# Combine of one group of images interleaved with attention of the next in a vision-tower kernel

### What does this kernel compute?

```python
h = edge(x); h = concat([cls_tok, h])                 # 16 x 257 x 256
h = h + attn(layernorm(h))                            # one head, q k^T masked by tril, softmax, v
y = rmsnorm(layernorm(h)) * gamma
logits   = einsum('bnd,esd->bnes', y, slot_norm)      # 8 experts x 128 slots
dispatch = softmax(logits, over n)
combine  = softmax(logits, over e and s)
slots = einsum('bnd,bnes->besd', y, dispatch)
eo    = gelu(slots @ w1 + b1) @ w2 + b2               # hidden 1024, per expert
out   = h + einsum('bmd,bnm->bnd', eo, combine)
```

### Which lines change?

The combine of a group and the attention of the next become one stage, `attention(g, prev)`, in which each engine goes through both in one fixed order: a piece of the one, a piece of the other. The two share the eight banks: the two halves of a combine product and its transposed result take turns in bank 7, the cT transposes of images 1 to 3 in banks 5 and 6, and the attention output of images 0 to 2 shares bank 2 with the values. In this stage cT has one buffer instead of two. The mask of an image now stands ahead of the low half of the transposed probabilities of the image before it on VectorE, and the exponentials ahead of the combine copies on ScalarE. The jump to the head of the loop moves behind the attention's last output. The first group's attention and the last group's combine keep the old order. Each image slot of the output store has a semaphore of its own. The core of the diff (PSUM banks; TensorE; ScalarE; VectorE):

```diff
...
-        _, cT_hi0, cT_hi1, cT_lo1, oT, fcls, _, cT_lo0 = phase(
-            ("next_x", [P, 2, R * D + 2 * C * NT], f32),
-            ("cT_hi0", [P, E, NT], f32r), ("cT_hi1", [P, E, NT], f32r), ("cT_lo1", [P, E, NT], f32r),
-            ("oT", [P, 2, C, NT], f32), ("fcls", [G, D], f32), ("gap", [P, 696], f32), ("cT_lo0", [P, E, NT], f32r))
+        _, cT_hi0, _, cT_lo0 = phase(
+            ("next_x", [P, 2, R * D + 2 * C * NT], f32), ("cT_hi0", [P, E, NT], f32r),
+            ("next_g", [P, 6112], f32), ("cT_lo0", [P, E, NT], f32r))
+        cT_hi1, _, cT_lo1 = phase(
+            ("cT_hi1", [P, E, NT], f32r), ("hi_gap", [P, 3088], f32), ("cT_lo1", [P, E, NT], f32r))
         cT_hi, cT_lo = (cT_hi0, cT_hi1), (cT_lo0, cT_lo1)
 
         ps = ctx.enter_context(nc.psum_tensor("ps", [P, 8 * 512], f32))
 
         def bank(k, n=1):
             return ps[:, 512 * k:512 * (k + n)]
...
+        def xT_bank(b, comb):
+            return bank(0) if comb or b % 2 == 0 else bank(7)
+
+        def pT_bank(b, comb):
+            return bank(0) if comb and b < G - 1 else bank(5)
+
+        def av_bank(b, comb):
+            return bank(2) if comb and b < G - 1 else bank(6)
+
+        def cT_bank(b, k, attn):
+            return bank(5 + k % 2) if attn and b >= 1 else bank(k)
+
+        def outT_bank(c, attn):
+            return bank(7) if attn else bank(4 + c)
+
+        def fin_bank(attn):
+            return bank(7) if attn else bank(6)
...
+            def comb_cT(g, b, k, attn):
+                n = (g * G + b - 1) * E // 2
+                if attn and b == 1 and k >= 2 or attn and b >= 2:
+                    pe.wait_ge(cT_split, n + E // 2 + k - 1)
+                if not attn and b >= 1:
+                    pe.wait_ge(cT_split, n + k + 1)
                 for e in (2 * k, 2 * k + 1):
                     for r in range(R):
-                        m = transpose(bank(k)[:, e % 2 * NQ + r * P:e % 2 * NQ + (r + 1) * P],
+                        m = transpose(cT_bank(b, k, attn)[:, e % 2 * NQ + r * P:e % 2 * NQ + (r + 1) * P],
                                       cexp[:, b, r, e * P:(e + 1) * P])
                 m.then_inc(cT_ready, 1)
 
-            def comb_out(g, b):
-                n = g * G + b
-                pe.wait_ge(cT_split, (n + 1) * E // 2)
-                if b == 0:
-                    pe.wait_ge(ccls_copied, g * 2 + 1)
+            def comb_out(g, b, c, attn):
+                n, k = g * G + b, 0 if attn else b % 2
+                if c == 0:
+                    pe.wait_ge(cT_split, (n + 1) * E // 2)
+                if c == 0 and b == 0:
+                    pe.wait_ge(ccls_copied, g + 1)
                     pe.wait_ge(eo_split, (g + 1) * E - 1)
-                if b == 1:
-                    pe.wait_ge(ccls_copied, g * 2 + 2)
-                if b >= 1:
+                if c == 0 and b == 1 and not attn:
+                    pe.wait_ge(ccls_copied, g + 2)
+                if not attn and b >= 1:
                     pe.wait_ge(outT_copied, n * C)
-                for c in range(C):
-                    for e in range(E):
-                        if b == 0 and c == 0 and e == E - 1:
-                            pe.wait_ge(eo_split, (g + 1) * E)
-                        o = b * D + c * P
-                        m = mm3(bank(4 + c)[:, 0:NT], slot_hi[:, e, o:o + P], slot_lo[:, e, o:o + P],
-                                cT_hi[b % 2][:, e, :], cT_lo[b % 2][:, e, :], e == 0, e == E - 1)
-                    m.then_inc(outT_ready, 1)
...
+            def comb_fcls(g):
+                pe.wait_ge(fin_done, (g + 1) * G)
+                for c in range(C):
+                    m = transpose(bank(7)[0:G, c * P:(c + 1) * P], ocls[:, c, :])
+                m.then_inc(fcls_ready, 1)
+
+            def attention(g, prev):
+                comb = prev is not None
+                if comb:
+                    comb_out(prev, 0, 0, True)
+                attn_xT(g, 0, comb)
+                if comb:
+                    comb_out(prev, 0, 1, True)
+                else:
+                    attn_xT(g, 1, comb)
                 attn_g(g, 0)
-                attn_v(g, 0)
+                if comb:
+                    comb_cT(prev, 1, 0, True)
+                    comb_cT(prev, 1, 1, True)
+                attn_v(g, 0, comb)
+                if comb:
+                    comb_cT(prev, 1, 2, True)
+                    comb_cT(prev, 1, 3, True)
+                    comb_fin(prev, 0, True)
+                    attn_xT(g, 1, comb)
                 for b in range(G):
                     attn_scores(g, b)
+                    if comb and b < G - 1:
+                        comb_out(prev, b + 1, 0, True)
                     if b >= 1:
-                        attn_pT(g, b - 1)
+                        attn_pT(g, b - 1, comb)
                     if b < G - 1:
                         attn_g(g, b + 1)
+                    if comb and b < G - 1:
+                        comb_out(prev, b + 1, 1, True)
                     if b >= 1:
-                        attn_out(g, b - 1)
+                        attn_out(g, b - 1, comb)
+                    if comb and b < G - 2:
+                        comb_cT(prev, b + 2, 0, True)
+                        comb_cT(prev, b + 2, 1, True)
+                    if comb and b < G - 1:
+                        comb_fin(prev, b + 1, True)
                     if b < G - 1:
-                        attn_v(g, b + 1)
+                        attn_v(g, b + 1, comb)
+                    if comb and b < G - 2:
+                        comb_cT(prev, b + 2, 2, True)
+                        comb_cT(prev, b + 2, 3, True)
                     if b < G - 2:
-                        attn_xT(g, b + 2)
-
+                        attn_xT(g, b + 2, comb)
+                if comb:
+                    comb_fcls(prev)
                 disp_yT(g, 0)
-                attn_pT(g, G - 1)
+                attn_pT(g, G - 1, comb)
                 disp_logits(g, 0)
...
+            def attention(g, prev):
+                comb = prev is not None
+                root1(g)
+                if comb:
+                    comb_oT(prev, 0, 0, True)
+                attn_front(g, 0, comb)
+                if comb:
+                    comb_oT(prev, 0, 1, True)
+                else:
+                    attn_front(g, 1, comb)
+                attn_g(g, 0)
+                if comb:
+                    comb_cT(prev, 1, 0, True)
+                    comb_cT(prev, 1, 1, True)
+                attn_v(g, 0)
+                if comb:
+                    comb_cT(prev, 1, 2, True)
+                    comb_cT(prev, 1, 3, True)
+                    attn_front(g, 1, comb)
+                for b in range(G):
+                    if b == G - 1:
+                        attn_pT(g, b - 1, comb)
+                        attn_cls(g, b - 1)
+                        disp_sqrt(g, 0)
+                        attn_exp(g, b)
+                    else:
+                        if comb:
+                            attn_exp(g, b)
+                            comb_oT(prev, b + 1, 0, True)
+                        if b >= 1:
+                            attn_pT(g, b - 1, comb)
+                            attn_cls(g, b - 1)
+                        attn_g(g, b + 1)
+                        if comb:
+                            comb_oT(prev, b + 1, 1, True)
+                        else:
+                            attn_exp(g, b)
+                        if comb and b < G - 2:
+                            comb_cT(prev, b + 2, 0, True)
+                            comb_cT(prev, b + 2, 1, True)
+                        attn_v(g, b + 1)
+                        if comb and b < G - 2:
+                            comb_cT(prev, b + 2, 2, True)
+                            comb_cT(prev, b + 2, 3, True)
+                    if b < G - 2:
+                        attn_front(g, b + 2, comb)
+
+                disp_yT(g, 0)
+                attn_pT(g, G - 1, comb)
+                attn_cls(g, G - 1)
...
+            def attention(g, prev):
+                comb = prev is not None
+                first_tokens(g, None)
                 link = Link(attn_link, g * A_LINKS)
+                attn_front(g, 0, comb)
+                if not comb:
+                    attn_front(g, 1, comb)
                 attn_g(g, 0)
+                if comb:
+                    comb_rinv(prev)
+                    comb_cT(prev, 1, 0, True)
+                    comb_cT(prev, 1, 1, True)
                 attn_v(g, 0)
+                if comb:
+                    comb_cT(prev, 1, 2, True)
+                    comb_cT(prev, 1, 3, True)
+                    comb_fin(prev, 0, True)
+                    attn_front(g, 1, comb)
                 attn_xhat(g, 2, link)
                 for b in range(G):
                     if b >= 1:
                         attn_rinv(g, b - 1, link)
-                        attn_pT(g, b - 1)
+                    if b >= 1 and not comb:
```

(189 more changed lines are left out.)

111 lines of the change are left out of this document (50 added, 61 removed).

### Where does the old version spend its time?

The page is one execution under the profiler, slowest core; times in us unless marked ns, Lnnn a source line. Parts: engine busy times, 40 slices in busy tenths (PEclk is TensorE's granted clock), DMA queues, the critical chain, the costliest instruction groups (busy, mean ns, idle before and its releaser), DMA issues.

```text
span 1443.6 us, 25587 instructions
## 1 busy us (share of the span) xinstructions
PE 1312.7 (91%) x8205; PEld 1159.3 (80%) x8205; DVE 1003.4 (70%) x1919; ACT 829.1 (57%) x1659; POOL 392.9 (27%) x315
## 2 busy tenths in 40 slices
PE   5877989999988889999998798999999787999998
PEld 4766768888887668888898676888889676889888
DVE  6677867767837886777766796786784797443443
ACT  3146876556525776555544686566553587655552
POOL 0002125444102104445300212444410211544420
PEclk9989999999999999999999999999999999999999
DMA  4000024343100003434200002434400001333310
GB/s 154 22 1 1 1 83 136 102 127 117 48 32 1 1 30 123 127 111 134 88 16 18 1 1 88 139 102 129 127 28 30 1 1 44 110 94 98 98 38 30
DMA packets 90403, 94.99 MB, mean 66 GB/s; under 512 B 6804, under 2 KB 82120, under 8 KB 90312
## 3 DMA queue, kind: packets, MB, share of 16 engines
q1 hardware_dynamic: 90312, 93.90, 21.0%
HBM read 86.03 MB, written 4.21 MB: 63 GB/s over the span
## 4 chain that ended last, share of the span: by engine, by line
PE 73%; DVE 13%; ACT 8%; issue 4%; DMA 1%; SPq 1%; DVEq 0%; ACTq 0%
PE ps L493 23%; PE ps L495 22%; PE ps L494 21%; PE ps L498 6%; PE ps L512 2%; ACT dT L1035 1%; DVE tmx L1541 1%; DVE d_lo L1221 1%; ACT d_hi L866 1%; DVE cmx L1532 1%; DVE slot_lo L1572 1%; DVE dT L1557 1%; ACT cexp L1021 1%; DMA xrow<-in_x_dram 1%; DVE yT_lo L1221 1%
## 5 line engine op out<-in xcount | busy, mean ns | idle before, releaser
L493 PE MATMUL ps<-w_hi,hT_lo 128*128 128x256 f32 x1024 | 293.9, 287 | 3.3 <-DVE hT_lo L1221 2.3
L495 PE MATMUL ps<-w_hi,hT_hi 128*128 128x256 f32 x1024 | 289.6, 283 | 0.0
L494 PE MATMUL ps<-w_lo,hT_hi 128*128 128x256 f32 x1024 | 289.2, 282 | 0.0
L444 POOL TENSOR_TENSOR w_lo<-w_in,w_hi 128x512 fp32r<-128x512 f32 x128 | 164.9, 1290 | 295.2 <-ACT w_hi L866 295.2
L1063 ACT ACTIVATE ps<-ps,b1T 128x512 f32<-128x512 f32 x256 | 168.0, 656 | 126.1 <-PE ps L495 126.0
L1221 DVE TENSOR_TENSOR hT_lo<-ps,hT_hi 128x512 fp32r<-128x512 f32 x256 | 173.8, 686 | 86.1 <-ACT hT_hi L866 75.6
L449 POOL TENSOR_TENSOR w_lo<-w_in,w_hi 128x512 fp32r<-128x512 f32 x128 | 165.6, 1294 | 243.4 <-DVE w_hi L1586 243.4
L493 PEld LDWEIGHTS ps<-w_hi,hT_lo 128*128 128x128 f32 x1024 | 195.2, 191 | 27.9 <-DVE eo_f L1593 11.0
L493 PE MATMUL ps<-slot_hi,w_lo 128*128 (+1 forms) x512 | 204.7, 400 | 0.2
L495 PE MATMUL ps<-slot_hi,w_hi 128*128 (+1 forms) x512 | 203.0, 396 | 0.0
L494 PEld LDWEIGHTS ps<-w_lo,hT_hi 128*128 128x128 f32 x1024 | 195.4, 191 | 9.2
(11 more groups left out here) (279 smaller groups left out, 2802.4 us busy)
## 6 DMA issues: line engine op xcount, KB each, us to landing
w_in<-in_L_ffn_w_dram SPq DMA_DIRECT2D x256, 256.0 KB, 2.9
xrow<-in_x_dram SPq DMA_DIRECT2D x14, 768.0 KB, 5.0
b_b<-in_L_ffn_b_dram SPq DMA_DIRECT2D x32, 128.0 KB, 3.0
out_dram<-hres SPq DMA_DIRECT2D x16, 256.0 KB, 2.1
gray<-gray SPq DMA_DIRECT2D x28, 112.0 KB, 2.4
x_p<-in_x_dram SPq DMA_DIRECT2D x2, 768.0 KB, 4.9
sn_n<-n_L_ffn_slot_embeds_dram SPq DMA_DIRECT2D x1, 1024.0 KB, 9.3
gray<-gray SPq DMA_DIRECT2D x28, 15.0 KB, 2.2
```

Source lines behind the costliest of these rows:

```text
L444: nc.gpsimd.tensor_tensor(w1_lo[:, q, :, :], w1_in[:, q % 2, :, :], w1_hi[:, q, :, :].bitcast(f32), ALU.subtract).then_inc(w1_split, 1)
L493: nc.tensor.matmul(o, w_lo, x_hi, start=first, stop=False, skip_group_check=shared)
L494: nc.tensor.matmul(o, w_hi, x_lo, start=False, stop=False, skip_group_check=shared)
L495: return nc.tensor.matmul(o, w_hi, x_hi, start=False, stop=last, skip_group_check=shared)
```

### How fast was the old version?

| | |
|---|---|
| median of 3 runs | 1450.09 us (1445.42 to 1450.34) |
| the profiled execution: its time, its span | 1445.42 us, 1443.6 us |
| TensorE matmul busy, weight loads | 1312.7 us (91%), 1159.3 us (80%) |
| VectorE, ScalarE, GpSimd busy | 1003.4 us (70%), 829.1 us (57%), 392.9 us (27%) |
| mean granted TensorE clock | 0.973 of full speed |

### Faster or slower?

Slower: a run takes 1.4% more time than it did.

The changed kernel took 1469.68 us against 1450.21 us, a ratio of 1.0137 (95% interval 1.0112 to 1.0162): slower by 19.5 us. The two profiled executions differ by more, 1470.99 against 1445.42 us; the one before is the fastest of its four. 4.3 us of that lie ahead of the first y, in the setup, which the change leaves as it was: the granted clock there was 0.89 after and 0.93 before.

The account below looks back on a forecast made before the run. TensorE was taken as the limit. Per boundary 1.7 + 1 + 3 + 1.75 - 1.4, about 6 us, less 3 us saved, left 3 us; three boundaries gave 9 us. Forecast 1458 us, between 1440 and 1473.

Parts of the forecast that it names:

- The start: First combine product of the merged stage: it needs all four cT_lo without transposes filling the wait, 1.7 us more per boundary.
- The further 1 us: Start of the merged stage: perhaps 1 us for xhat, the normalised attention tokens, made during the combine before.
- The end: Last image of the merged stage: pT_lo stands behind the mask, 1.5 to 2 us before the next product, summed as 1.75.
- The middle: Inside the merged stage: ScalarE copies combine halves only after exponentials that wait for the mask, 1 us for each of three images.
- The discount: At each boundary: what the filling saves elsewhere, an estimated 3 us taken off the sum of about 6 us.
- The clock: TensorE's half-rate clock after gaps: spared by even filling, only in the faster case ending at 1438 us; faster had chance 0.28.
- The jump: TensorE's wait behind the jump to the loop head, 3.4 us: it moves to the dispatch and does not go away.

### Why the prediction had the side right and the size wrong

**The main cause.** Merging combine and attention made the kernel 19.5 us slower because VectorE's order at the two ends of the merged stage keeps TensorE waiting, and because TensorE's products then run under a lower granted clock: over the whole execution 0.958 to 0.960, against 0.964 to 0.973 in the kernel before. With three of VectorE's orders mended (the low half of the third image's probabilities ahead of the last image's mask, three of the first image's four low halves of the combine weights ahead of the expert sum, the class-token result behind y, the input of the dispatch) and everything else of the change kept, the kernel took 1448.89 us, 0.9996 of the kernel before (0.9979 to 1.0012), at a clock of 0.966 to 0.975. With the orders left as they were and only products that nobody reads put into the two longest waits, it took 1460.05 us at 0.967 to 0.971: by that run up to half of the 19.5 us is the clock, 7.0 us by the three passages of its trace and 9.6 by the medians. The middle of the stage, where the two are interleaved, is neutral. In the last of the three passages from the experts of one group to the dispatch of the next, the one without a jump, the stage had grown by 7.0 us, 3.7 of it in longer waits of TensorE and the rest almost all in slower products.

**The start, forecast as 1.7 us and perhaps 1 us more: the first right.** The forecast said that the transposes of the second image no longer fill the wait for the first image's low halves. TensorE's wait there went from 1.7 to 3.6 us. Making three of the four low halves ahead of the expert sum took 1.4 us off it and brought the kernel from 1.0137 to 1.0073 of the old time. The further 1 us, for attention's normalised tokens, was 0.8 us in one passage of three and nothing in the others.

**The end, forecast as 1.75 us: right size, half the reason.** The forecast put it down to the low half of the probabilities standing behind the mask. That wait did go from 1.4 to 3.5 us. But the same order in the old kernel cost nothing (0.9991 of its time), because y then comes earlier and its wait of 2.2 us goes. In the merged stage y cannot come earlier: the class-token result, which needs TensorE's work behind that very product, stands ahead of y's norm on VectorE, and VectorE stood idle 3.55 us for it. Either order mended alone took 2.0 to 2.3 us of waiting off the stage, and both together no more than one. The Trainium skill says in "TensorE: Matmul & The Clock Gate", section "Architectural detail: the array is 16× 32×32, not 1× 128×128", that ScalarE and VectorE are strict FIFO; the trace agrees, the norm's input was written at 1154.2 us and the norm began at 1158.66, right behind the class-token result.

**The middle, forecast as 3 us of new waits: wrong.** The forecast feared that the exponentials ahead of the combine copies would hold each of three products for 1 us. The waits in the middle are 1.5 us in all, 0.5 of them for these copies, against 1.9 us of waits (1.7 for the transposed tokens, 0.2 for the residual) that went.

**The discount, 3 us per passage for "what the filling saves elsewhere": no ground, and harmless by luck.** It had no row behind it, and no row shows such a saving in the passage without a jump. But it cancelled the 3 us that were feared in the middle and did not come: the forecast's sum was 3 us net, and TensorE's waits in that passage grew by 3.7. Three times 3 us is 9 us; the forecast of 1458 took 8.

**The clock, put at nothing: this step failed.** The forecast priced each new wait by its length alone and named the half-rate clock only as something that even filling might spare. It went the other way: behind the wait of 3.6 us the granted clock was 0.78 and 0.88 in two stretches of 5 us, behind the one of 3.5 us it was 0.50, where the old kernel had 1.00 in the same passage. With products that nobody reads put into the two waits, the clock stayed at 1.00 and the stage fell from 73.15 to 71.04 us with no operand ready earlier; the kernel fell from 1469.68 to 1460.05 us. By an estimate from the two profiled executions, slower products are 13.9 us of the three passages' 19.5, and 12.8 of these lie behind y, outside the merged stage. How much of this lower clock behind y each of the waits ahead of it and the jump causes was not separated. The Trainium skill says of this gate, in "TensorE: Matmul & The Clock Gate", section "Part 1: The HAM clock gate (the "warmup" mystery)": "the default state is throttled, and activity releases the throttle"; the run with the idle products agrees, 1.00 against 0.93 over the stage.

**The jump, whose wait was forecast to move to the dispatch and not to go away: half right.** From sum to sum it costs 5.4 and 6.7 us behind the merged stage, and 4.8 to 4.9 us with the orders mended, against 7.7 to 7.9 us between combine and attention. That is why the passages with a jump lost 5.2 and 6.7 us and the one without it lost 7.7. But in its new place in the changed kernel the price is hardly a wait: behind y TensorE waited 15.3 and 15.0 us in the passages with a jump and 14.8 us in the one without, under a granted clock of 0.90, 0.90 and 0.95.

### What carries over to other kernels?

Before two stages are interleaved, look at which waits of the bounding engine the mixing can reach: here the old waits lay at the ends, where there is nothing to mix, and the merge took the fillers away from one end and tied a new chain into the other. On an engine that works in order, a small result for the output (here 4 x 256) must not stand ahead of what the next stage waits for. Price a new wait on TensorE by the slower products behind it too: here two waits that were 4 us longer together cost nearly 3 us more through the clock in one stage (an estimate), and the clock was a third to a half of the whole loss by the run that kept it up.

### What was not expected of the hardware?

Within one execution of the changed kernel two passages with the same 3.6 us for cT_lo and 3.5 us for pT_lo took 69.67 and 71.38 us from the expert sum to y. In the first seventh of the stage the granted clock was 1.00 in the one and 0.84 in the other, in the last seventh 0.83 and 0.65. So one and the same wait costs more or less clock from one time to the next, about 1.7 us here. The effects of the single edits, each of which also moves where the waits lie and two of which take away about the same 2 us of waiting, do not add up: they came to 11.6, 7.1, 9.6 and 8.2 us under the 1469.68 us of the changed kernel. The setup differed by 4.3 us between the profiled executions before and after, at a clock of 0.93 and 0.89; whether that belongs to the execution or to the kernel is not shown. The effects per passage are therefore told by the waits and the granted clock first, and by the medians second.
